# TensorE turns a batch's probabilities at the head of its step, ahead of mask and scores

### What does this kernel compute?

```python
# _ln_c / _ln_t: subtract the mean over channels, divide by the deviation
x = x + _L0_conv_ref(_ln_c(x), wq, bq, wk, bk, wv, bv, wo, bo)
t = _to_tokens(x)
t = t + _L0_ffn_ref(_ln_t(t), gate_w, gate_b, W1, b1, W2, b2)
...
# in _L0_conv_ref
q, k, v = x @ wq.T + bq, x @ wk.T + bk, x @ wv.T + bv    # then split into 8 heads of 32
k_unf, v_unf = _unfold(k), _unfold(v)                    # the 49 neighbours of each pixel
logits = jnp.einsum('ndhw,ndkhw->nkhw', q, k_unf) * scale
attn = jax.nn.softmax(logits, axis=1)
out = jnp.einsum('nkhw,ndkhw->ndhw', attn, v_unf)
return out @ wo.T + bo
```

### What was edited?

TensorE's list is put in another order within a step. The transposes of batch k-3 and their two waits, which stood behind the scores of batch k, stand ahead of the mask and scores, behind the turn of step 0. The weighting of values with batch k-4 then follows the scores directly. No instruction is added or taken away, and no wait is changed.

```diff
@@ -614,6 +614,16 @@
                         turn(xn, ps_tr).then_inc(ln1_turned, 1)
 
+                    b, kb = lag(j, k, 3)
+                    if b.inside:
+                        for count in due(probabilities_made, b.lin(BATS, kb + 1)):
+                            pe.wait_ge(probabilities_made, count)
+                        for count in due(turned_probabilities_kept, b.lin(BATS, kb - 1)):
+                            pe.wait_ge(turned_probabilities_kept, count)
+                        for u in range(UNITS[kb // G]):
+                            mm = pe.transpose(ps_t[kb % 2][0:KK, u, :], s_sb[:, kb, u, :], id_sb[:, :])
+                        mm.then_inc(probabilities_turned, 1)
+
                     if j.inside:
                         if k == 0:
@@ -643,16 +653,6 @@
                         mm.then_inc(scores_made, 1)
-
-                    b, kb = lag(j, k, 3)
-                    if b.inside:
-                        for count in due(probabilities_made, b.lin(BATS, kb + 1)):
-                            pe.wait_ge(probabilities_made, count)
-                        for count in due(turned_probabilities_kept, b.lin(BATS, kb - 1)):
-                            pe.wait_ge(turned_probabilities_kept, count)
-                        for u in range(UNITS[kb // G]):
-                            mm = pe.transpose(ps_t[kb % 2][0:KK, u, :], s_sb[:, kb, u, :], id_sb[:, :])
-                        mm.then_inc(probabilities_turned, 1)
```

### What did one profiled run look like?

One profiled execution on the slowest core, in us unless ns is written; L12 is line 12 of the kernel. 1 busy time (PEld: TensorE's weight loads), 2 busy tenths in 40 slices (PEclk: granted clock), 3 DMA queues, 4 the chain that ended last, 5 costly groups with the idle time before them and its releaser, 6 DMA issues.

```text
span 1777.0 us, 74614 instructions
## 1 busy us (share of the span) xinstructions
PE 1687.9 (95%) x28028; PEld 1510.7 (85%) x28028; DVE 1257.8 (71%) x4239; ACT 1009.3 (57%) x3486; POOL 1201.1 (68%) x1163
## 2 busy tenths in 40 slices
PE   5999999999999999999999983999999999999997
PEld 5888888888888888888888862999999999999996
DVE  4577767777777777777767656777777777777775
ACT  3655555555555555555555543556666666655554
POOL 2577777777777677777777762566666666666665
PEclk9999999999999999999999985999999999999999
DMA  4654344343434434334343334677777777777775
GB/s 123 180 181 143 102 116 121 107 120 101 116 107 122 116 102 116 108 107 134 101 115 108 99 91 150 161 172 170 171 172 174 174 172 173 171 171 170 170 171 92
DMA packets 177678, 243.03 MB, mean 137 GB/s; under 512 B 25580, under 2 KB 142588, under 8 KB 177004
## 3 DMA queue, kind: packets, MB, share of 16 engines
q1 hardware_dynamic: 136140, 182.89, 34.7%
q0 software_dynamic: 41184, 55.37, 18.3%
HBM read 156.34 MB, written 86.29 MB: 137 GB/s over the span
## 4 chain that ended last, share of the span: by engine, by line
PE 73%; POOL 10%; issue 9%; DVE 5%; DMA 1%; SPq 1%; ACT 0%; DVEq 0%; POOLq 0%; ACTq 0%
PE pf_h L775 18%; PE pf_y L802 16%; PE ps_s L643 8%; PE ps_qk L595 6%; PE ps_o L671 5%; PE ps_t L654 4%; POOL q_bd L1308 4%; PE ps_vy L748 3%; PE ps_vy L708 3%; POOL s_sb L1289 3%; PE ps_qk L602 3%; PE pf_x L788 3%; PE ps_vy L732 2%; PE ps_s L630 2%; DVE x_sb L887 1%
## 5 line engine op out<-in xcount | busy, mean ns | idle before, releaser
L1364 POOL DMA_INDIRECT out<-f_y,f_id x210 | 364.0, 1733 | 240.6 <-ACT f_y L1266 202.4
L1289 POOL TENSOR_TENSOR s_sb<-s_sb,rs 128x360 f32<-128x360 f32 x336 | 220.7, 657 | 225.4 <-DVE rs L1017 222.9
L1164 ACT ACTIVATE s_sb<-ps_s,mx 128x120 f32<-128x120 f32 x784 | 275.7, 362 | 87.6 <-DVE mx L1005 87.6
L1325 POOL DMA_INDIRECT slots<-xn,pos x224 | 220.0, 982 | 58.1 <-issue 53.6
L775 PE MATMUL pf_h<-f_xh,f_wh 128*128 128x256 f32 x840 | 248.6, 296 | 3.9 <-DVE f_wl L1095 2.1
L643 PE MATMUL ps_s<-k_pad,q_bd 128*64 128x70 f32 (+2 forms) x5152 | 245.6, 236 | 0.0
L802 PE MATMUL pf_y<-w_hi,f_hh 128*128 x840 | 243.4, 290 | 1.6 <-DVE f_t L1132 1.6
L1266 ACT ACTIVATE f_y<-f_t,f_cw 128x256 f32<-128x256 f32 x210 | 95.7, 502 | 259.8 <-DVE f_t L1132 259.7
L1095 DVE TENSOR_TENSOR f_wl<-f_w,f_wh 128x1024 fp32r<-128x1024 f32 x105 | 128.6, 1225 | 161.8 <-ACT f_wh L1235 161.8
L775 PE MATMUL pf_h<-f_xl,f_wh 128*128 128x256 f32 x840 | 239.3, 285 | 0.0
L775 PE MATMUL pf_h<-f_xh,f_wl 128*128 128x256 f32 x840 | 239.2, 285 | 0.0
(11 more groups left out here) (138 smaller groups left out, 4541.6 us busy)
## 6 DMA issues: line engine op xcount, KB each, us to landing
f_w<-in_W SPq DMA_DIRECT2D x105, 512.0 KB, 4.5
f_x<-slots SPq DMA_DIRECT2D x105, 272.0 KB, 2.8
v_win<-v_pad SPq DMA_DIRECT2D x488, 40.0 KB
v_win<-v_pad SPq DMA_DIRECT2D x244, 60.0 KB
x_in<-in_x SPq DMA_DIRECT2D x56, 224.0 KB, 3.4
v_pad<-v_sb SPq DMA_DIRECT2D x224, 56.0 KB
x_res<-in_x SPq DMA_DIRECT2D x56, 224.0 KB, 2.8
out<-x_sb SPq DMA_DIRECT2D x56, 224.0 KB, 3.2
```

Of the source, the lines that this page charges most:

```text
L1164: mm = act.activation(s_sb[:, kb, t, :], ps_s[kb % 2][:, t], ACT.Exp, bias=mx[:, kb, t:t + 1], accum_out=sm[:, kb, t:t + 1])
L1289: pool.tensor_tensor(s_sb[:, kb, 0:n, :], s_sb[:, kb, 0:n, :], rs[:, kb, 0:n].unsqueeze(2).broadcast_to([P, n, KK]), ALU.mult).then_inc(pr ...
L1325: pool.indirect_dma_start(slots, bass.IndirectOffsetOnAxis(ap=pos[0:HT, o.parity, 2 * h + i:2 * h + i + 1], axis=0), xn2[0:HT, o.parity, h ...
L1364: pool.indirect_dma_start(out, bass.IndirectOffsetOnAxis(ap=f_id[:, i.slot(4), h, :], axis=0), f_y[:, i.slot(4), h, :], None, compute_op=A ...
```

### What were the times without the change?

| what | before |
|---|---|
| time, median of 3 runs | 1780.89 us (1779.15 to 1785.94) |
| profiled execution: its time, its span | 1778.89 us, 1777.0 us |
| mean granted TensorE clock | 0.98 of full speed |
| busy: TensorE, VectorE, GpSimd, ScalarE | 95%, 71%, 68%, 57% of the span |
| attention, 60 to 1100 us: TensorE waiting for VectorE's low part of the heads (oT_lo) | 10.3 us |
| attention: TensorE waiting for the normalised input (xn) | 8.5 us |
| attention: TensorE waiting for turned probabilities in SBUF (pT), or for probabilities (s_sb) | 1.5 us, 0.2 us |
| attention: VectorE idle until scores are there (ahead of L1005) | 109.3 us |

### What happened to the run time?

The edit cost 0.84% of the run time.

The kernel became slower: 1794.33 us (median of 6 runs, 1790.22 to 1796.81) against 1779.99 us before in 6 runs; the ratio is 1.0084, with a 95% interval of 1.0066 to 1.0102, or 14 us. The profiled execution has a span of 1795.0 us; the granted clock, 0.979 of full speed, is as before (0.98).

A forecast was written before the change was run, and what follows sets the result against it. TensorE has hardly any idle time in the attention, so waits made or ended decide: 56 bands at up to 0.3 us, 17 us, less a third, add 12 us to the kernel before, giving 1792 us, range 1780 to 1806 us.

The forecast's parts named there:

- The place: Band's head, step 0: two transposes now between turn and mask lengthen a tight chain through scores and maxima to the low heads.
- The size: Step 0's transposes: up to 0.3 us in each of 56 bands, 17 us in all, cut to 12 us.
- a third for bands with time to spare: Subtracted from the 17 us over 56 bands, as some bands would take less than 0.3 us; leaves 12 us.
- The reason given beside it: Step 0's transposes no longer fill TensorE's time between scores and weighting, which needs the low heads; part of the 0.3 us.
- No change in the other steps: Steps other than 0: scores come later, but the exponentials end two or more microseconds ahead of TensorE; no change expected.
- The way to the other side: Earlier exponentials halve TensorE's waits for low heads and normalised input (10.3 and 8.5 us): 1771 us; faster by over 0.5%, 0.10.

### Why was the prediction right in time and place, and wrong in a part of the reason?

I predicted 1792 us, and the kernel took 1794.33 us. The main cause: in step 0 of each band the change puts two transposes, 0.22 us, between the turn of the normalised input and the mask and scores of batch 0. That stretch is on a chain that comes round once in a band: VectorE's normalised input, TensorE's turn, the scores of batch 0, VectorE's maxima and its further work up to the low heads (the low part of the weighted values), and by way of TensorE, VectorE and GpSimd the normalised input of a later band. The changed kernel's timeline shows the way round, with what ended the idle time ahead of each link:

```profile
708.64 0.45 PE L671 MATMUL ps_o<-pT,v_win 120*32 120x16 f32 x32 [0.62 <-DVE oT_lo L1024]
...
710.84 0.17 DVE L986 TENSOR_TENSOR rank<-ps_vy,slot_base 112x16 f32<-112x16 f32 x1 [0.65 <-PE ps_vy L697]
...
711.25 0.79 POOL L1289 TENSOR_TENSOR s_sb<-s_sb,rs 128x360 f32<-128x360 f32 x1 [2.23 <-DVE rs L1017]
...
721.93 0.47 DVE L866 TENSOR_SCALAR xn<-x_in,mv,rs 112x256 f32<-112x256 f32 x1 [0.80 <-POOL rs L1318]
...
723.23 0.60 PE L602 MATMUL ps_qk<-id_sb,xn 112*128 112x112 f32 x4 [0.41 <-DVE xn L866]
```

The last row is the turn of the next band; the turn ahead of these rows started at 704.46 us. 56 x 0.22 us is 12.3 us of the 14.3 us measured; where the other 2 us come from is open. With the transposes ahead of the scores in step 0 alone the kernel lost 0.88%, with the whole change 0.84%; with the pair done twice in step 0 it lost 1.58%, and with the pair done twice in step 5 0.90%. The bands' lengths say the same. From one band's low part of the input to the next (the last 52 of each trace) the median was 18.45 us before and 18.70 us in the changed kernel; it was 18.48 us with the pair ahead of the turn, 18.95 us with the pair done twice in step 0, and 18.73 us with it done twice in step 5.

Point by point:

- *The place.* I said that a tight chain at the band's head, from the turn through the scores and maxima, would be lengthened by step 0's transposes. This held: moved ahead of the turn, with all else as changed, the transposes of step 0 left a loss of 0.22% in place of 0.84%.
- *The size.* I took 0.3 us a band and subtracted a third for bands with time to spare, which gave 12 us (two thirds of 17 us are 11). Both terms were off, and they made up for each other: the pair takes 0.22 us there, and hardly a band has time to spare. With the pair moved in step 0 alone, the median band grew by the whole of it, from 18.45 to 18.67 us, and in the kernel before the low heads already ended a wait of TensorE in 51 of the last 52 bands. That the product fits better than its factors is luck.
- *The reason given beside it.* I said that the transposes would no longer fill TensorE's time between the scores of batch 0 and the weighting of step 1, which needs the low heads and had no spare time. This step failed as a cause. With the transposes ahead of the turn that filling is missing too, and TensorE waited 37.8 us for the low heads, as in the changed kernel (38.3 us), yet the loss was 0.22%. The scores' delay costs. The low heads are on the chain, but how long TensorE has waited by the time they come does not lengthen it.
- *No change in the other steps.* I expected none, and this missed twice. TensorE's list got shorter, because a pair of transposes takes 0.22 to 0.27 us ahead of a mask and 0.37 us ahead of a weighting: with the transposes ahead in steps 1 to 5 alone TensorE was busy for 29.3 us less. None of it came out as time; TensorE's waits for the normalised input and the low heads rose from 18.8 to 50.7 us, and the kernel was 0.27% slower, not faster. Where these 4.7 us come from stays open. A part is at the beginning of the attention: the first turn after 60 us of the trace starts at 61.9 us there, 61.0 us before and 63.5 us in the changed kernel. Another part is in the bands: the shortest quarter of them took up to 18.29 us before, and up to 18.46 us there.
- *The way to the other side.* Earlier copies of the turned probabilities were to bring TensorE's waits for the low heads and the normalised input down from 18.8 us by half. They rose to 69.0 us.

The kernel before thus had two things of about the same length, TensorE's list (95% busy, with 18.8 us listed for the two waits) and the chain. The change made the list shorter and the chain longer, and the longer of the two counts.

The Trainium skill, on the page "Perfetto Trace Analysis", section "Identifying the Most-Contended Engine", advises to work first on the engine with the highest occupancy, and warns that a busy share of matmuls is a poor measure of how close TensorE is to its limit. The runs agree with the warning: with the transposes ahead in steps 1 to 5 alone, 29.3 us less of TensorE's busy time bought nothing. Had the busy time alone set the kernel's time, the change would have gained up to 34.7 us.

### What carries over to other kernels?

When an engine is nearly always busy and a chain of dependences through several engines is as long as its list, ask of each place in the list whether the chain passes there: 0.22 us more in each of 56 bands cost 13 us between turn and scores, and 2 us, inside the spread of the runs, at the end of a band, where TensorE waits anyway. Put work that nothing in the chain needs ahead of the instruction that waits, not behind it. Do not read the sum of an engine's waits as what could be won: 58 us of waits stood in a kernel that was 0.22% slower than one with 19 us. And do not read the name beside a wait as its cause: of an instruction that waits for several things, the list names the one that ended last, which in one kernel here was a copy that the instruction did not need.

### What did the runs show of the hardware that was not expected?

What an instruction takes on TensorE depends on its neighbours. The same pair of fp32 transposes takes 0.36 to 0.37 us from its start to the next start where it stands behind scores and ahead of weightings (32 columns of weights). Ahead of a bf16 mask it takes 0.22 us behind the turn of the input, 0.25 us behind the ranks or the gate and 0.27 us behind a weighting. Three take 0.47 us ahead of a weighting and 0.33 us ahead of a mask. In the attention of the changed kernel, and of the kernel before:

```profile
733.86 0.33 PE ps_t L624 x3
734.19 0.10 PE ps_s L640
```

```profile
719.35 0.47 PE ps_t L654 x3
719.82 0.38 PE ps_o L671 x32
```

What comes behind makes a difference by itself. Late in the attention of the changed kernel, where some work of a band falls away, a pair stands twice behind the same projection of the heads, once ahead of a mask (0.22 us) and once ahead of a weighting (0.31 us):

```profile
1041.99 0.38 PE L624 MATMUL ps_t<-id_sb,s_sb 128*120 128x128 f32 x2
1042.21 0.32 PE L640 MATMUL ps_s<-mask_sb,id_bf 128*128 128x360 bf16 x1
...
1075.92 0.38 PE L624 MATMUL ps_t<-id_sb,s_sb 128*120 128x128 f32 x2
1076.23 0.45 PE L671 MATMUL ps_o<-pT,v_win 120*32 120x16 f32 x32
```

Both of these, a mask of step 0 and a weighting of an even batch, have three waits ahead of them in the kernel's text, so the number of waits does not explain it. Which property of the weightings does was not tried. The ends of matmuls are modelled, so the starts are compared here. The Trainium skill says the same of the ends ("Perfetto Trace Analysis", section "Tensor Engine Instruction (MATMUL, LD_WEIGHTS)"): the profiler works them out from the size of the instruction. The trace agrees in so far as the two pairs just shown are both busy for 0.38 us, while the next start comes after 0.31 us in one and 0.22 us in the other.
